# An attention and feed-forward layer on eight cores: the first feed-forward tile's gate and up products in the last two attention slots, a plain first pair, down-weight sums on VectorE

## The chip, the cores and the metric

One Trainium2 chip; the same program runs on eight of its cores, one batch element of 4096 tokens on each, with no exchange between them. The time is that of the slowest core, in device microseconds (us). The engines of a core are TensorE (PE, matmuls; PEld in the profile is its weight load), VectorE (DVE), ScalarE (ACT), GpSimd (POOL) and SyncE (SP, which issues the DMAs here). Each runs its instructions in program order and waits on semaphores.

## What is computed

Per core, x is 4096 x 1024 (f32):

```python
mixed = silu(causal_conv4(x @ W_qkv.T))          # 2048 channels: q, k (8 heads of 64), v (16 heads of 64)
z     = x @ W_z.T
beta  = sigmoid(x @ W_b.T);  g = -exp(A_log) * softplus(x @ W_a.T + dt_bias)
# per head, token by token:
S = S * exp(g_t);  delta = (v_t - S.T k_t) * beta_t;  S = S + outer(k_t, delta);  o_t = S.T q_t / 8
h = o * silu(z);  h = h * rsqrt(mean(h*h) + eps) * norm_weight
x1 = layernorm(x + h @ W_out.T)
# feed-forward: activations in 8 bits per row, weights in {-1, 0, 1} times one scale each
gate = silu(actq(x1) @ wq(w_gate).T);  up = actq(x1) @ wq(w_up).T        # 1024 -> 4096
out  = layernorm(x1 + actq(gate * up) @ wq(w_down).T)                    # 4096 -> 1024
# actq(x) = round(x * 127 / max|x|) * max|x| / 127,  wq(w) = clip(round(w / mean|w|), -1, 1) * mean|w|
```

## The kernel before

**Two phases.** There are NTT = 32 tiles of 128 tokens. Phase one (`*_phase1` on each engine) runs slots t = -3 to 33; slot t does the recurrence of tile t in chunk form and, around it, parts of the work of other tiles. Phase two (`*_ffn`) runs the feed-forward tiles 0 to 31.

**A slot.** The spine of `pe_slot` is six rounds of small 64 x 64 products (`pe_round`, in two halves), each copied out by `v_round` and `a_round` before the next, then `pe_PW`, `pe_PS`, `pe_KU` and `pe_MU`, with DVE's `v_W`, `v_U` (writes Ut), `v_S`, `v_t1` and last `v_O` (the output sum, which ends a slot here). Between these stand *units*: products of other tiles that use the two banks of PSUM in `Gp` in turn. They are the projections `qkv`, the convolution `conv`, the `z` projection, `E`, `QK`, `NT` and the output projection `OUT` of tile t - 1. `unit_order` lists them, and from it follows which bank each takes and whose emptying it waits for (`wait_bank_free`). Input projections run up to two groups ahead, so slots 29 to 31 have no `qkv` and `conv` left, and the last `z` (of tile 31) stands in slot 29.

**After a slot.** Tile p's output is gated by POOL (`pool_gate`), squared by ACT (`a_sq`), summed (`v_meansq`), taken to the power -0.5 by POOL, scaled (`v_hn`), transposed by DMA (`hnfm`), projected (`u_OUT`), added to x (`v_OUT`), normalised by ACT (`a_ln`) and stored to the DRAM tensor `x1s`. For tile 31 that runs in slots 32 and 33, which hold nothing else.

**Weights.** The three f32 feed-forward matrices stream through `wblk` in 96 blocks of 512 KB, read twice (absolute sum, then codes); `place(t, i)` puts six list entries in a slot and five from slot 26 on. DVE's share is `v_cap` (line 1242), ACT's `a_w`. The fp8 codes go to the DRAM tensor `w8s`. `sync_codes` loads the gate codes (wg8) in slot 30 and the up codes (wu8) in slot 31, two of eight pieces at a time, where the weights of the attention projections lay.

**Feed-forward.** For a tile t, `pe_gu` makes for each of eight chunks cc a gate and an up product (8 matmuls of 512 columns each, lines 1124 and 1131) in four banks, so it runs two chunks ahead of ACT's silu (line 1816) and DVE's `v_h` (product and scale, line 1486, and maximum, line 1491). In chunk 3 DVE also quantises the next tile (`v_xquant`, lines 1464 to 1477), whose transpose goes through `sync_xq`. After the chunks DVE sets the row scale (`v_hscale`, line 1501) and makes the 8-bit h (`v_hq`), and SP transposes it into A11 and A12 (even tile) or A21 and A22 (odd tile). Two tiles are a pair p, whose down product is a Strassen scheme of seven products M1 to M7 of 16 matmuls each (`down_mm`, line 1138) instead of eight: M5 after the odd tile, M3 behind chunk 0 of the next even tile, the other five (`pe_rest`) after that tile. The scheme needs five sums of down-weight quarters, made once by POOL at the start (`pool_wsum`, 40 operations of 128 x 1024 fp8, line 805), and sums of A by DVE. The last pair is plain: eight products (`pe_last_a`, `pe_last_b`).

## Time and profile before

| | us |
|---|---|
| three runs | 2743.98, 2801.93, 2743.33 (median 2743.98) |
| the profiled execution | 2751.01 |
| its spans by core | 2726.3 to 2749.5; the profile shows core 6, 2749.5 |
| PE busy | 2464.9 |
| DVE busy | 1854.7 |
| ACT busy | 1184.3 |
| POOL busy | 846.6 |

The mean granted clock of TensorE is 0.952 to 0.959 of 2.4 GHz on the eight cores. Busy time of PE contains overlap, since matmuls are pipelined. A releaser in square brackets is what ended an engine's idle time, and the number ahead of it is how long it was idle.

### The profile page before, as it was taken

How to read it: one execution, taken by the hardware profiler on the slowest of the kernel's cores; microseconds unless marked ns; L12 is line 12 of the kernel's file. 1: busy time of each engine (PE TensorE's matmuls, PEld its weight loads, DVE VectorE, ACT ScalarE, POOL GpSimd, SP SyncE). 2: the span in 40 equal slices, each digit the busy share in tenths (PEclk: the TensorE clock that was granted, in tenths of full speed). 3: DMA queues.
4: the chain of work that ended last, by engine and by line, in shares of the span. 5: the costliest groups of instructions: out<-in, count | busy, mean ns of one | idle time of the engine just before them, and what ended most of it. 6: DMA issues, size and time to landing. Idle time of an engine off the chain costs nothing.

```text
span 2749.5 us, 75507 instructions; the slowest of 8 cores (2726.3 to 2749.5 us)
## 1 busy us (share of the span) xinstructions
PE 2464.9 (90%) x28889; PEld 1426.2 (52%) x29014; DVE 1854.7 (67%) x3067; ACT 1184.3 (43%) x1684; POOL 846.6 (31%) x831
## 2 busy tenths in 40 slices
...
GB/s 173 141 132 116 126 137 106 154 154 119 146 141 118 140 154 124 151 148 94 199 119 115 62 70 77 76 82 72 82 63 59 83 78 73 84 70 74 54 62 69
DMA packets 333918, 295.48 MB, mean 107 GB/s; under 512 B 262016, under 2 KB 282624, under 8 KB 333056
## 3 DMA queue, kind: packets, MB, share of 16 engines
...
## 4 chain that ended last, share of the span: by engine, by line
PE 79%; DVE 8%; issue 7%; DMA 2%; ACT 1%; POOL 1%; DVEq 1%; POOLq 0%; SPq 0%; ACTq 0%
PE Fp L1131 16%; PE Fp L1124 15%; PE Fp L1138 12%; PE Gp L838 7%; PE Fp L993 5%; PE Gp L868 4%; PE Gp L855 4%; PE Gp L958 4%; PE Fp L1001 3%; PE Gp L910 3%; PE Gp L1138 2%; DVE x1t L1366 1%; DMA wblk<-w 1%; PE Fp L1031 1%; PE Fp L1051 1%
## 5 line engine op out<-in xcount | busy, mean ns | idle before, releaser
L1816 ACT ACTIVATE sil<-Fp,xsc 128x512 f32<-128x512 f32 x256 | 175.7, 687 | 822.9 <-PE Fp L1124 804.7
L1124 PE MATMUL Fp<-wg,xqfm 128*128 128x512 fp8e4 x2048 | 486.2, 380 | 21.8 <-DMA xqfm<-xq 20.8
L1131 PE MATMUL Fp<-wu,xqfm 128*128 128x512 fp8e4 x2048 | 487.3, 381 | 9.1 <-DVE h L1486 9.1
L820 POOL TENSOR_TENSOR lnvo<-lnvo,mhalf 128x1 f32<-128x1 f32 x32 | 18.1, 566 | 1179.8 <-DVE lnvo L1573 1179.8
L1486 DVE SCALAR_TENSOR_TENSOR h<-Fp,xsc,sil 128x512 f32<-128x512 f32 x256 | 191.7, 749 | 235.4 <-PE Fp L1131 232.4
L1124 PEld LDWEIGHTS Fp<-wg,xqfm 128*128 128x128 bf16 x2048 | 200.8, 98 | 265.7 <-issue 26.0
L1131 PEld LDWEIGHTS Fp<-wu,xqfm 128*128 128x128 bf16 x2048 | 200.9, 98 | 254.4 <-issue 15.4
L838 PE MATMUL Gp<-xfm,wqkvT 128*128 128x256 bf16 x2048 | 252.6, 277 | 21.0 <-DVE wqkvT L1216 13.5
L838 PEld LDWEIGHTS Gp<-xfm,wqkvT 128*128 128x128 bf16 x2048 | 193.5, 99 | 51.6 <-issue 22.1
L1799 ACT ACTIVATE h<-h,mgc,hsc 128x1024 f32<-128x1024 f32 x128 | 149.9, 1231 | 114.2 <-DVE hsc L1500 114.2
L1272 DVE CAST NY<-Fp 128x512 bf16<-128x512 f32 x192 | 131.8, 687 | 93.2 <-PE Fp L1001 93.1
L1491 DVE TENSOR_REDUCE hmx<-h 128x1 f32<-128x512 f32 x256 | 175.6, 686 | 26.8 <-DVE h L1486 0.5
L1655 ACT ACTIVATE Nt<-Fp 128x512 bf16<-128x512 f32 x256 | 149.3, 596 | 73.4 <-PE Fp L1001 71.6
L993 PEld LDWEIGHTS Fp<-NY,Nt 64*64 64x64 bf16 x4096 | 119.7, 111 | 114.1 <-issue 114.0
L1138 PE MATMUL Fp<-wd,A 128*128 128x512 fp8e4 x784 | 176.7, 379 | 1.0 <-DVE Mv L1543 1.0
L993 PE MATMUL Fp<-NY,Nt 64*64 64x128 bf16 (+1 forms) x4096 | 157.3, 218 | 20.5 <-DVE NY L1273 19.1
L1507 DVE TENSOR_SCALAR hq<-h 128x1024 bf16<-128x1024 f32 x128 | 101.6, 797 | 83.6 <-ACT h L1799 83.5
L855 PE MATMUL Gp<-raw,diag 128*128 128x256 bf16 x1024 | 140.9, 282 | 16.1 <-DVE Mt L1293 5.3
L958 PE MATMUL Gp<-woutT,hnfm 128*128 128x512 bf16 x449 | 119.5, 411 | 28.3 <-DMA hnfm<-hn 17.7
L868 PE MATMUL Gp<-wzT,xfm 128*128 128x512 bf16 x450 | 125.2, 426 | 15.0 <-issue 14.0
L1138 PEld LDWEIGHTS Fp<-wd,A 128*128 128x128 bf16 x784 | 76.6, 98 | 93.7 <-issue 4.5
L1273 DVE TENSOR_TENSOR NY<-Fp,NY 128x512 bf16<-128x512 f32 (+2 forms) x192 | 124.1, 647 | 0.0
(188 smaller groups left out, 4328.7 us busy)
## 6 DMA issues: line engine op xcount, KB each, us to landing
wblk<-w SPq DMA_DIRECT2D x192, 512.0 KB, 5.2
...
```

What stands on the lines that cost most here:

```text
L838: r = e.matmul(ps[:, o * 256:(o + 1) * 256], lhsT=wqkvT[:, c:c + 128], rhs=xf2(g, ic), start=(ic == 0), stop=(ic == 7))
L855: r = e.matmul(ps[:, o * 256:(o + 1) * 256], lhsT=diag[:, (oc * 4 + j) * 128:(oc * 4 + j + 1) * 128], rhs=raw[:, oc * 260 + 1 + j: oc * 26 ...
L868: r = e.matmul(gbank(u), lhsT=xf(tau, ic), rhs=wzT[:, zc * 4096 + ic * 512: zc * 4096 + (ic + 1) * 512], start=(ic == 0), stop=(ic == 7))
L958: r = e.matmul(gbank(u), lhsT=hnfm[:, m * 128:(m + 1) * 128], rhs=woutT[:, oc2 * 4096 + m * 512: oc2 * 4096 + (m + 1) * 512], start=(m == ...
L993: r = e.matmul(o, lhsT=n_t, rhs=mv, start=True, stop=True)
L1124: r = e.matmul(psg, lhsT=xqfm[:, xb + ic * 128: xb + (ic + 1) * 128], rhs=wg8[:, ic * INNER + cc * 512: ic * INNER + (cc + 1) * 512], star ...
L1131: r = e.matmul(psu, lhsT=xqfm[:, xb + ic * 128: xb + (ic + 1) * 128], rhs=wu8[:, ic * INNER + cc * 512: ic * INNER + (cc + 1) * 512], star ...
L1138: r = e.matmul(bank, lhsT=a[:, k * 128:(k + 1) * 128], rhs=b[:, k * 512:(k + 1) * 512], start=(first and k == 0), stop=(k == 15), skip_gro ...
L1486: e.scalar_tensor_tensor(out=h2[:, cc * 512:(cc + 1) * 512], in0=psu, scalar=xsc[:, 5 + 2 * (t % 2):6 + 2 * (t % 2)], in1=sil[:, (cc % 2) ...
L1491: e.tensor_reduce(out=hmx[:, cc:cc + 1], in_=h2[:, cc * 512:(cc + 1) * 512], axis=AX.X, op=ALU.max, apply_absolute_value=True).then_inc(s_ ...
L1799: e.activation(out=h2[:, q * 1024:(q + 1) * 1024], in_=h2[:, q * 1024:(q + 1) * 1024], func=AF.Identity, scale=hsc[:, 2:3], bias=mgc[:, 0: ...
L1816: e.activation(out=sil[:, (cc % 2) * 512:(cc % 2) * 512 + 512], in_=psg, func=AF.Silu, scale=xsc[:, 4 + 2 * (t % 2):5 + 2 * (t % 2)]).then ...
```

## The change

1. *Tile 0 moves forward.* `unit_order` and the engines' slots get 16 more units: gate and up products of feed-forward tile 0, four of each in slot 30 and four of each in slot 31 (`gate_cc`, `up_cc`). ACT's silu (`a_gate0`) and DVE's h and maximum (`v_h0`) stand in the slots too, and DVE quantises tile 0 at the end of the rounds of slot 29 and scales tile 0's h and quantises tile 1 there in slot 31. `pe_ffn` begins with tile 1.
2. *Codes and z earlier.* `z` of tile 31 stands earlier in slot 29 (`last_z`); all gate and up codes load in slot 29; `place` gives six blocks to every slot. Buffers are laid out anew in SBUF, so that those of tile 0 lie where attention is done first.
3. *The end of attention moves back.* What followed slot 31 for tile 31 stands between chunks of feed-forward tile 1 (`v_end_of_attention`, `a_sq`, `a_ln`, and the output projection behind chunk 5). Tile 1 waits for the last output sum, since its banks are Fp's.
4. *The first pair is plain*: 64 matmuls after tile 1 (`pe_first_a`) and 64 after tile 2 (`pe_first_b`).
5. *Weight sums on DVE* (`v_wsums`): the same 40 operations, two behind each `v_h` of tiles 2 and 3 and one in tile 4. POOL has none.
6. *The tail*: the last pair's sums and normalisation in the order tile 30, tile 31, each as soon as its data are there.

```diff
     def z_tiles(t):
-        return [0, 1] if t == -1 else [t + 2] if 0 <= t < NTT - 2 else []
+        return [0, 1] if t == -1 else [t + 2] if 0 <= t < NTT - 3 else []
+
+    def gate_cc(t, pos):
+        if t == NTT - 2:
+            return {"conv0": [0], "z0": [1], "conv1": [2], "z1": [3]}.get(pos, [])
+        if t == NTT - 1:
+            return {"qkv0": [4], "E1": [5], "kvk": [6], "z0": [7]}.get(pos, [])
+        return []
+
+    def up_cc(t, pos):
+        if t == NTT - 2:
+            return {"qkv1": [0], "qkv2": [1], "conv2": [2], "qkv3": [3]}.get(pos, [])
+        if t == NTT - 1:
+            return {"E0": [4], "conv0": [5], "qkv1": [6], "qkv2": [7]}.get(pos, [])
+        return []
+
+    def last_z(t, pos):
+        return [NTT - 1] if t == NTT - 3 and pos in ("conv0", "qkv1") else []
 
     def place(t, i):
-        if t < 26:
-            return (t + 1) * 6 + i
-        return 162 + (t - 26) * 5 + i if i < 5 else None
+        return (t + 1) * 6 + i
...
     def sync_codes(e, t, i):
-        if t < NTT - 2 or t >= NTT or i >= 4:
-            return
-        m = t - (NTT - 2)
+        if t != NTT - 3 or i == 1:
+            return
+        m = 0 if i == 0 else 1
         if i == 0:
-            wait_codes_stored(e, m)
+            wait_codes_stored(e, 0)
             wait_filled(e, ("conv", NTT - 4, 3))
+            e.wait_ge(s_halo, 8 * NG)
+            e.wait_ge(s_x1s[0], 16)
+            e.dma_start(out=sil[:], in_=x1_d[0:128, :]).then_inc(s_x1[0], 16)
+        elif i == 2:
+            wait_codes_stored(e, 1)
             wait_filled(e, ("z", NTT - 1, 1))
-        for c in (2 * i, 2 * i + 1):
+        for c in {0: range(8), 2: range(4), 3: range(4, 8)}[i]:
...
     def sync_ffn(e):
...
+        sync_x1store(e, NTT - 2)
+        e.wait_ge(s_mu, NTT)
+        e.wait_ge(s_sf, 2 * NTT)
+        sync_wd(e, 1)
+        for q in range(4):
+            sync_hq(e, 0, q)
+        sync_wd(e, 3)
+        sync_hnfm(e, NTT - 1)
+        sync_x1g(e, 2)
+        sync_wd(e, 0)
+        sync_wd(e, 2)
...
     def pool_ffn(e):
-        for n in range(4):
-            e.wait_ge(s_wdl[n], 16)
-        pool_wsum(e, wdsum6, wd11, wd12, ALU.add)
-        pool_wsum(e, wd12, wd12, wd22, ALU.subtract)
-        pool_wsum(e, wdsum1, wd11, wd22, ALU.add)
-        pool_wsum(e, wdsum7, wd21, wd22, ALU.add)
-        pool_wsum(e, wd21, wd21, wd11, ALU.subtract)
...
+    def pe_first_a(e):
...
+        down_mm(e, psolA, A11, wd12, True)
+        down_mm(e, psolA, A12, wd22, False).then_inc(s_f[12], 1)
+        down_mm(e, psolB, A11, wd11, True)
+        down_mm(e, psolB, A12, wd21, False).then_inc(s_f[11], 1)
...
     def pe_ffn(e):
-        e.wait_ge(s_w8l[0], 128)
-        e.wait_ge(s_w8l[1], 128)
-        for t in range(NTT):
+        for t in range(1, NTT):
             p = t // 2
             e.wait_ge(s_xqf[t % 2], 16 * (p + 1))
             for cc in range(8):
                 pe_gu(e, t, cc)
-                if t % 2 == 0 and p >= 1 and cc == 0:
+                if t == 1 and cc == 5:
+                    u_OUT(e, NTT - 1, 0)
+                    u_OUT(e, NTT - 1, 1)
+                if t % 2 == 0 and p >= 2 and cc == 0:
                     pe_M3(e, p - 1)
-            if t == NTT - 1:
+            if t == 1:
+                pe_first_a(e)
+            elif t == 2:
+                pe_first_b(e)
+            elif t == NTT - 1:
                 pe_last_a(e, p)
                 pe_last_b(e, p)
...
+    def v_wsum(e, c, out, a, b, op):
+        r = e.tensor_tensor(out=out[:, c * 1024:(c + 1) * 1024], in0=a[:, c * 1024:(c + 1) * 1024],
+                            in1=b[:, c * 1024:(c + 1) * 1024], op=op, saturate=False)
+        if c == 7:
+            r.then_inc(s_ws, 1)
+
+    def v_wsums(e, t, cc):
...
+        if t == 2:
+            v_wsum(e, cc, wdsum1, wd11, wd22, ALU.add)
+            v_wsum(e, cc, wdsum6, wd11, wd12, ALU.add)
...
+        if t == 3:
+            v_wsum(e, cc, wd12, wd12, wd22, ALU.subtract)
+            v_wsum(e, cc, wdsum7, wd21, wd22, ALU.add)
+        if t == 4:
+            v_wsum(e, cc, wd21, wd21, wd11, ALU.subtract)
```

On TensorE, slot 31 before, its rounds and what follows up to the first `pe_PW`. Lines 993 and 1001 are the two halves' round products; nothing else stands among them:

```order
L993 MATMUL Fp<-NY,Nt 64x128 x16
L1001 MATMUL Fp<-Nt,NY 64x64 x16
L993 MATMUL Fp<-NY,Nt 64x128 x16
L1001 MATMUL Fp<-Nt,NY 64x64 x16
L993 MATMUL Fp<-NY,Nt 64x48 x16
L1001 MATMUL Fp<-Nt,NY 64x32 x16
L993 MATMUL Fp<-NY,Nt 64x48 x16
L1001 MATMUL Fp<-Nt,NY 64x32 x16
L993 MATMUL Fp<-NY,NtL 64x32 x32
L1015 MATMUL Fp<-NY,KL 64x64 x16
```

The same stretch of slot 31 in the changed kernel, where lines 1085 and 1093 are the rounds, 1037 a gate unit and 1049 an up unit of tile 0:

```order
L1037 MATMUL Gp<-wg,xqfm 128x512 x8
L1085 MATMUL Fp<-NY,Nt 64x128 x16
L1093 MATMUL Fp<-Nt,NY 64x64 x16
L1049 MATMUL Gp<-wu,xqfm 128x512 x8
L1085 MATMUL Fp<-NY,Nt 64x128 x16
L1093 MATMUL Fp<-Nt,NY 64x64 x16
L1037 MATMUL Gp<-wg,xqfm 128x512 x8
L1085 MATMUL Fp<-NY,Nt 64x128 x16
L1093 MATMUL Fp<-Nt,NY 64x64 x16
L1049 MATMUL Gp<-wu,xqfm 128x512 x8
L1085 MATMUL Fp<-NY,Nt 64x48 x16
L1093 MATMUL Fp<-Nt,NY 64x32 x16
```

A unit of eight wide matmuls now stands ahead of every half round from the first to the fifth.

On VectorE, chunks 6 and 7 of feed-forward tile 3 before, with the sum of A11 and A12 (line 1511) and the scale steps:

```order
L1486 SCALAR_TENSOR_TENSOR h<-Fp,xsc,sil 128x512
L1491 TENSOR_REDUCE hmx<-h 128x1
L1511 TENSOR_TENSOR A<-A 128x2048
L1486 SCALAR_TENSOR_TENSOR h<-Fp,xsc,sil 128x512
L1491 TENSOR_REDUCE hmx<-h 128x1
L1496 TENSOR_REDUCE hsc<-hmx 128x1
```

The same chunks in the changed kernel (line 1676 is the weight sum):

```order
L1649 SCALAR_TENSOR_TENSOR h<-Fp,xsc,sil 128x512
L1654 TENSOR_REDUCE hmx<-h 128x1
L1676 TENSOR_TENSOR wd<-wd 128x1024
L1676 TENSOR_TENSOR wdsum<-wd 128x1024
L1698 TENSOR_TENSOR A<-A 128x2048
L1649 SCALAR_TENSOR_TENSOR h<-Fp,xsc,sil 128x512
L1654 TENSOR_REDUCE hmx<-h 128x1
L1676 TENSOR_TENSOR wd<-wd 128x1024
L1676 TENSOR_TENSOR wdsum<-wd 128x1024
L1659 TENSOR_REDUCE hsc<-hmx 128x1
```

Two fp8 operations stand behind each pair of h and maximum, and ahead of the sum for which M5 waits.

## Rows read from the trace of the kernel before

**Rows 1.** The page's header.
```profile
span 2749.5 us, 75507 instructions; the slowest of 8 cores (2726.3 to 2749.5 us)
```

**Rows 2.** Table by stretch: slots 28 to 31, gap, tiles 0, 1, 4, 5.
```profile
core 6: us, PE busy (x) PEld busy (x) DVE busy (x) ACT busy (x) POOL busy (x), PEclk, DMA share, GB/s
1242.55:1283.87 41.32, 34.90 (x716) 25.13 (x720) 32.66 (x57) 25.91 (x37) 23.70 (x24) 0.96 0.40 114
1283.87:1329.58 45.71, 27.21 (x608) 18.62 (x612) 33.61 (x53) 20.86 (x28) 21.24 (x17) 0.81 0.47 143
1329.58:1370.80 41.22, 25.32 (x594) 18.56 (x596) 30.34 (x53) 16.99 (x22) 16.50 (x13) 0.71 0.61 216
1370.80:1406.37 35.57, 22.25 (x510) 17.73 (x512) 27.23 (x46) 13.31 (x17) 11.82 (x10) 0.65 0.48 161
1406.37:1447.58 41.21, 5.88 (x16) 2.13 (x18) 10.15 (x19) 3.43 (x3) 6.51 (x6) 0.54 0.25 69
1447.58:1481.52 33.94, 33.08 (x140) 14.29 (x141) 18.16 (x26) 6.78 (x9) 19.37 (x10) 0.92 0.62 192
1481.52:1520.92 39.40, 31.15 (x130) 13.02 (x128) 31.73 (x33) 9.90 (x12) 39.40 (x19) 0.91 0.24 47
...
1637.33:1682.10 44.77, 44.77 (x209) 20.28 (x208) 28.32 (x51) 10.14 (x12) 1.10 (x2) 1.00 0.33 89
1682.10:1716.76 34.66, 34.66 (x163) 15.71 (x161) 22.75 (x37) 10.51 (x13) 0.00 (x0) 1.00 0.25 54
```

**Rows 3.** Timeline of the gap: start us, us, engine line op [idle before, releaser].
```profile
1406.37 1.23 DVE L1340 TENSOR_TENSOR OW<-Fp,OW 128x1024 f32<-128x1024 f32 x1
...
1440.85 1.22 DVE L1464 TENSOR_REDUCE xsc<-x1g 128x1 f32<-128x1024 f32 x1 [11.80 <-DMA x1g<-x1s]
...
1443.95 0.69 DVE L1477 TENSOR_SCALAR xq<-x1g 128x1024 bf16<-128x1024 f32 x1
...
1447.58 3.57 PE L1124 MATMUL Fp<-wg,xqfm 128*128 128x512 fp8e4 x8 [20.80 <-DMA xqfm<-xq]
```

**Rows 4.** Timeline, start of the feed-forward part: down-weight loads, POOL's sums.
```profile
1446.78 9.24 SPq L600 DMA_DIRECT2D wd<-w8s  x4
...
1462.15 16.65 POOL L805 TENSOR_TENSOR wdsum<-wd 128x1024 fp8e4<-128x1024 fp8e4 x8 [32.08 <-DMA wd<-w8s]
...
1468.24 2.35 DVE L1472 TENSOR_SCALAR x1g<-x1g,xsc 128x1024 f32<-128x1024 f32 x1
```

**Rows 5.** Timeline of tile 4's last chunks and tile 5's first gate product.
```profile
1629.49 1.89 PE L1131 MATMUL Fp<-wu,xqfm 128*128 128x512 fp8e4 x8
...
1630.29 3.49 DVE L1511 TENSOR_TENSOR A<-A 128x2048 bf16<-128x2048 bf16 x3
1631.22 1.89 PE L1124 MATMUL Fp<-wg,xqfm 128*128 128x512 fp8e4 x8
...
1633.69 0.75 DVE L1486 SCALAR_TENSOR_TENSOR h<-Fp,xsc,sil 128x512 f32<-128x512 f32 x1
...
1635.15 0.74 DVE L1486 SCALAR_TENSOR_TENSOR h<-Fp,xsc,sil 128x512 f32<-128x512 f32 x1
...
1651.94 1.89 PE L1124 MATMUL Fp<-wg,xqfm 128*128 128x512 fp8e4 x8
```

**Rows 6.** Timeline of DVE around the last round, slots 28 and 31.
```profile
1266.52 0.42 DVE L1277 TENSOR_TENSOR NY<-Fp,NY 128x256 bf16<-128x256 f32 x1
...
1271.83 1.28 DVE L1315 TENSOR_TENSOR Ut<-Fp,OW 64x512 bf16<-64x512 f32 x2 [1.60 <-PE Fp L1031]
...
1390.25 0.42 DVE L1277 TENSOR_TENSOR NY<-Fp,NY 128x256 bf16<-128x256 f32 x1 [0.65 <-PE Fp L993]
...
1391.71 0.74 DVE L1242 TENSOR_SCALAR wblk<-wblk,srep 128x1024 f32<-128x1024 f32 x1
...
1394.07 1.28 DVE L1315 TENSOR_TENSOR Ut<-Fp,OW 64x512 bf16<-64x512 f32 x2 [1.01 <-PE Fp L1031]
```

**Rows 7.** Timeline of the tail: last down sum, last normalisation.
```profile
2740.07 0.75 DVE L1537 SCALAR_TENSOR_TENSOR ot<-Gp,hsc,ot 128x512 f32<-128x512 f32 x1 [6.16 <-PE Gp L1138]
...
2745.62 0.81 DVE L1579 TENSOR_SCALAR ot<-ot,lnvo 128x1024 f32<-128x1024 f32 x1 [0.52 <-POOL lnvo L820]
```

More of the change, by code:

```diff
@@ L253, in build_nc @@
     sgs = sA("sgs", [128, 100], F32)
-    wblk = [sA("wblk%d" % i, [128, 1024], F32) for i in range(5)]
-    w8o = [sA("w8o%d" % i, [128, 1024], F8) for i in range(3)]
     esA.close()
@@ L264, in build_nc @@
     wu8 = sB("wu8", [128, 8 * INNER], F8)
+    sil = sB("sil", [128, 2 * 512], F32)
+    xq = sB("xq", [128, 1024], BF16)
+    xqfm0 = sB("xqfm0", [128, 1024], BF16)
+    xsc = sB("xsc", [128, 8], F32)
+    hsc = sB("hsc", [128, 8], F32)
+    hmx = sB("hmx", [128, 16], F32)
+    h2 = sB("h2", [128, 4096], F32)
+    x1g0 = sB("x1g0", [128, 1024], F32)
+    A21 = sB("A21", [128, 2048], BF16)
+    hq = sB("hq", [128, 4096], BF16)
+    A11 = sB("A11", [128, 2048], BF16)
+    A12 = sB("A12", [128, 2048], BF16)
+    x1g1 = sB("x1g1", [128, 1024], F32)
+    xqfm1 = sB("xqfm1", [128, 1024], BF16)
+    bst = [sB("bsto%d" % i, [128, 12], F32) for i in range(2)]
+    lnv = [sB("lnvo%d" % i, [128, 8], F32) for i in range(2)]
+    gap = sB("gap", [128, 216], F32)
     wd11 = sB("wd11", [128, 8192], F8)
```

498 lines of the change are left out of this document (332 added, 166 removed).

## The prediction

> **What bounds the kernel now.** The profile's header gives a span of 2749.5 us for the slowest core [rows 1]. Engine shares over two unlike phases say little, so the table by stretch comes next, cut at each slot's last VectorE (DVE) operation [rows 2]. Three regimes show. In the feed-forward part, tiles 4 and 5 take 44.77 and 34.66 us, PE is busy for all of both at a clock of 1.00, and DVE has 16.4 and 11.9 us to spare: there TensorE's (PE's) matmuls are the price. In attention slot 28, an ordinary one, PE has 34.9 of 41.3 us, DVE 32.7. In slots 29, 30 and 31 the projections of further tiles have run out, PE works 27.2, 25.3 and 22.3 us at a granted clock of 0.81, 0.71 and 0.65 (a mix of the levels 2.4 and 1.2 GHz), and the slots still take 45.7, 41.2 and 35.6 us, since a chain of small products and DVE copies sets them. Between the phases lie 41.21 us with 5.9 us of matmuls. The timeline of that gap [rows 3] shows a single thread: output sum of tile 31 at 1406.37, its gating, transpose and output projection, a store and a load back, a quantisation from 1440.85 to 1444.64, and one more transpose, until the first gate matmul at 1447.58. Last come rows of the feed-forward start [rows 4] and of its steady state [rows 5].
>
> **The sum.** It is made against the profiled execution, 2751.0 us; the median of the runs is 7.0 us lower, and I move the difference onto the median. Time is counted from E, the start of the last attention tile's output sum (1406.37). Before, the first matmul of tile 5 stands at 1651.94 [rows 5], 245.6 us after E, and all later tiles keep their matmuls, their waits and their VectorE work. So I ask when tile 5 starts in the changed kernel, how much later E comes, and what the tail saves.
>
> *From E to tile 5.* Eight feed-forward matmuls start 1.73 us before the next eight [rows 5], so a chunk (gate and up) is 3.45 us, a tile of eight chunks 27.6, and a product of sixteen matmuls 3.45. Tile 1 starts at E+1.4, behind the output sum (1.23 us) and its signal. After six chunks, at 22.1, come the 16 matmuls of the last output projection. They need the transpose that SyncE (SP) now issues behind the store of tile 30 (normalised by ScalarE after two silus, about 9), one down-weight load, four transposes and a second load, at 2.3 us of issue for a load (9.24 for four) [rows 4]: it lands near 24, so PE stands about 2 us. Then 3.45 for the projection, two chunks, and the 64 matmuls of `pe_first_a`, 13.8: tile 2 starts at E+48.3.
>
> From here VectorE sets the pace, because of the 40 down-weight sums. No row of before has an fp8 operation on VectorE. The nearest rows bound it: a bf16 sum of 2048 elements comes every 1.14 us (three in 3.49) [rows 5], so 1024 elements cost 0.6 if fp8 is packed in the same way and 1.14 if it isn't; GpSimd (POOL) took 2.1 (eight in 16.65) [rows 4], which is the far end. I take 1.14, the cost of one element per cycle, because every f32 row of 512 elements on VectorE (0.69) is on that line and only 16-bit ones run below it. The Trainium skill (VectorE: DVE Perf Modes, What auto-detection actually checks) keeps the packed two-source mode for tensors that are all 16-bit; by it the sum would go by 1.14, not by 0.6, and the trace agrees in that only bf16 rows are packed.
>
> An h and its maximum take 1.46 us (1633.69 to 1635.15) [rows 5]. So a chunk costs VectorE 1.46 + 2.28 = 3.75 us in tiles 2 and 3, more than PE's 3.45, and one quantisation of 3.8 us [rows 3] comes on top in each tile. PE runs two chunks ahead, so it waits only for h of chunk 5 before the last up product. In tile 2, h of chunk 0 is at 51.8, of chunk 5 at 51.8 + 18.8 + 3.8 = 74.4; tile 2's products end at 76.9 (1 us lost) and the 64 of `pe_first_b` at 90.7. VectorE meanwhile ends its chunks at 85.6, scales and requantises until 91.6 and closes pair 0 until 97.3, so tile 3's first h is 3 us late. With two normalisations (1.7) its chunk 5 is at 121.6 and its last product ends at 124.3 instead of 118.3. M5 then waits for the sum of A11 and A12, queued behind chunk 6's two weight sums: 130.5 instead of 124.3. M5 ends at 134.0. In tile 4 (one sum per chunk) M3 waits 0.8 us for the copy of M5; gate and up end at 165.8, and M2 at 169.3. M1 waits for the fifth weight sum, whose last piece follows chunk 7 on VectorE, at 173.8: 4.6 us. Four more products: tile 5 starts at E+187.6. **Gain 245.6 - 187.6 = 58.0 us**. It is made of 39.8 us of gap, and of tile 0's 27.6 less what the plain pair and the moved projection add; the stalls stay alike, about 20 us on each side. Before they came from POOL's sums: a VectorE scaling of 0.75 us took 2.35 beside them [rows 4], and tiles 0 and 1 took 33.9 and 39.4 us [rows 2].
>
> *The slots.* Sixteen units of 1.73 us go into slots 30 and 31, 13.8 us of matmuls each, where before PE stood idle 15.9 and 13.3 us. In slot 30 they stand where slot 28 has its projections, so the slot becomes an ordinary one (41.3 us) with four h/maximum pairs of 1.46 us extra on VectorE. Two of these fall between the last round and Ut, where slot 28 takes 5.3 us (1266.52 to 1271.83) [rows 6]; I price the slot 3.0 us longer. In slot 31 the eight units stand between the rounds, which took 19.5 us to the last one (1370.80 to 1390.25), at half clock and partly idle. Hidden altogether they cost 0, bare 13.8; I take 6: slot 28, at full clock and with about 9 us of units between the same rounds, is there after 24.0 us (1242.55 to 1266.52), some 3.5 of them for score products that slot 31 has not, and 24.0 - 3.5 + 4.8 is 25.3. Behind the rounds the scale (0.8) and tile 1's quantisation (3.8) now stand ahead of Ut, where 3.8 us passed before with 1 us idle: 3.3 more. At full clock the rest is 1 us shorter. Slot 31: +8.3. Slot 29 gets the first quantisation (3.8) but loses a z product at half clock between PW0 and PW1: -0.5. The weight stream makes six blocks in slots 26 to 28, not five, at 0.74 us each [rows 6]: +2.2. **Slots: +13.0 us.**
>
> The 8 MB of gate and up codes all load in slot 29. They are costed at nothing: SP issues the gate codes while it would wait for tile 27's store anyway, and slot 30 of before carried 216 GB/s for 41 us with the same six weight loads landing in 7 us. If that cover went, the weight roundings on VectorE would wait, at most some 5 us.
>
> The moved quantisation in slot 29 runs beside a POOL operation of 2.1 us, and its two scalings are of the sort that took 2.35 instead of 0.75 [rows 4]; that is 1 us within the -0.5. By the row both scalings may be caught, 3.2 us. The Trainium skill (SBUF — State Buffer, SBUF: two separate sides) has the port pair of these engines as an exclusive lock, held for a whole instruction; by it only what is left of the one POOL operation is lost, at most 2.1.
>
> *The tail.* The last store now holds tile 31 alone, and its normalisation no longer waits for tile 30's, which was the last to start, at 2745.62 [rows 7], 5.5 us after the last down sum; three short steps and one scaling take 3: **-2.5 us.**
>
> Together 58.0 + 2.5 - 13.0 = **47.5 us**: 2703.5 against the profiled 2751.0, and against the median 2743.98 - 47.5 = 2696.5; I say 2697.
>
> **The rivals.**
> 1. *The fp8 sums are packed.* For it: bf16 sums are. Against: fp8 is no 16-bit type. The chunk is then 2.66 us, under PE's 3.45; the 17 us lost in tiles 2 to 4 shrink to 2: 2682.
> 2. *The products are hidden in the slots.* For it: 15.9 and 13.3 us of idle PE, and the low clock that the filling may lift. Against: they stand ahead of rounds in program order. Slots +3 instead of +13: 2687.
> 3. *The products lie bare on the slots' chain.* For it: TensorE is in order, and the chain sets the slots. Slot 31 +15.6, slot 30 +10, the rest as above: 27, so 2711.
> 4. *Slower.* Each of the 16 units stands bare with its VectorE pair, 16 x (1.73 + 1.46) = 51.0, and the two quantisations (7.6) and the added roundings (2.2) too: 60.8 against 60.5 saved, 2744. Beyond 3.2 us for a unit it decides for slower. Against it: slot 28 hides as many units.
> 5. *The sums cost POOL's 2.1 us.* A chunk is 5.7 us; tiles 2 and 3 lose about 15 us more each and tile 4 six: 2733.
>
> **How the numbers follow.** My forecast, 2697 within about 10 us, gets 0.50, rival 1 0.12, rival 2 0.14, rival 3 0.14, rival 4 0.04, rival 5 0.06. Of all that, 1 and 2 lie below 2689 (2% faster, which is about what a measurement of this kernel can tell), and a fifth of the forecast's own share: 0.36 faster. Rival 4 is slower by over 2% only where it doubles: 0.02. The rest, 0.62, is within 2%. The range goes down to rival 1 with a little slack, 2676, and up past rival 3, 2720.
>
> **What would show it.** Right: the fp8 sums at 1.1 to 1.25 us each on VectorE; tile 1's first gate matmul within 2 us of the last attention sum; slot 30 near 44 and slot 31 near 44 us at a clock above 0.9; PE waiting for VectorE in tile 3 and M5, and for the fifth sum at M1; tile 5 about 188 us after E; 34.66 and 44.77 us alternating from there. Wrong: sums near 0.6 or 2.1 us; slot 31 under 38 or over 50 us; a wait for the codes or for tile 0's transpose in slot 30; tile 1 held by its own transpose.

## The result and the profile after

The changed kernel takes 2702.64 us (median, 2699.98 to 2704.67), the kernel before 2743.87 us in the same comparison: a ratio of 0.985, 95% interval 0.983 to 0.987. The forecast was 2697 us: the gain is 41 us where 47.5 were forecast. The ratios here and below leave out executions in which the cores of one die ran slower at a lower clock, the medians do not, and in one experiment too few were left for a ratio.

The page's header and the table by stretch of the changed kernel (as [rows 1, 2]): slots 28 to 31, then tile 1, tile 2, tile 3, tile 4, each with the products behind it. The shown core is another one than before.

```profile
span 2701.7 us, 75503 instructions; the slowest of 8 cores (2684.4 to 2701.7 us)
```

```profile
core 4: us, PE busy (x) PEld busy (x) DVE busy (x) ACT busy (x) POOL busy (x), PEclk, DMA share, GB/s
...
1235.71:1276.03 40.32, 34.44 (x716) 24.86 (x720) 33.46 (x58) 26.25 (x38) 24.40 (x25) 0.96 0.44 133
1276.03:1323.23 47.20, 29.20 (x608) 19.40 (x612) 38.64 (x60) 19.84 (x26) 22.15 (x18) 0.73 0.98 289
1323.23:1366.93 43.70, 39.05 (x669) 22.18 (x668) 35.51 (x60) 23.57 (x30) 16.20 (x13) 0.90 0.38 113
1366.93:1408.30 41.37, 32.19 (x566) 19.03 (x568) 33.28 (x61) 15.30 (x21) 11.81 (x10) 0.86 0.24 68
1408.30:1452.63 44.33, 35.44 (x143) 15.11 (x145) 22.61 (x32) 8.29 (x11) 6.76 (x6) 0.86 0.72 172
1452.63:1508.91 56.28, 55.58 (x258) 24.91 (x257) 42.44 (x63) 15.10 (x17) 0.00 (x0) 1.00 0.26 61
1508.91:1552.37 43.46, 33.44 (x146) 14.12 (x144) 40.30 (x57) 6.54 (x10) 1.10 (x2) 0.92 0.32 86
1552.37:1606.85 54.48, 50.20 (x226) 22.30 (x225) 39.10 (x56) 14.16 (x17) 0.00 (x0) 0.97 0.23 44
```

The row of the gap (41 us at 5.9 us of PE) is gone. Slots 30 and 31 carry 39.1 and 32.2 us of PE work at a clock of 0.90 and 0.86 (0.71 and 0.65 before), in little more time. VectorE is busy in 40.3 of 43.5 us of the stretch of tile 3, and PE waits for it there: it is the bound.

The cores differ by several us in any one slot, so I read each distance on all eight cores and give medians. E is the start of tile 31's output sum, as in the prediction.

| median of 8 cores, us | before | changed | forecast for the change |
|---|---|---|---|
| slots 26 to 28, sum | 122.6 | 124.0 | +2.2 |
| slot 29 | 43.9 | 47.6 | -0.5 |
| slot 30 | 40.0 | 44.3 | +3.0 |
| slot 31 | 35.9 | 40.5 | +8.3 |
| E to tile 2 | | 55.4 | E+48.3 |
| E to tile 5 | 244.9 | 197.1 | E+187.6 |
| last down sum to the end (shown core) | 9.4 | 6.7 | -2.5 |

Slots 26 to 31 +13.9 (243.5 to 257.3), feed-forward start -47.8, tail -2.7: 36.6 us. The spans (mean of the two dies' medians, 2734.2 and 2691.6) differ by 42.6. Of the 6.0 us between, 3.5 lie ahead of slot 26, which begins at 1147.0 before and 1143.5 here; in the later profiles, none of which changes anything there, it begins between 1142.1 and 1151.0, so that is spread and no effect. The rest is left over because medians of parts need not add up. From tile 5 to the end every core takes 1097.5 to 1097.6 us before and 1094.8 to 1094.9 here, which is the tail's gain and nothing else.

The gap's timeline (as [rows 3]) shows the largest miss. Tile 31's `hn` is ready at 1423.06 (its VectorE operation starts at 1421.83 and takes 1.23), and SP issues its transpose only at 1431.94:

```profile
1408.30 1.23 DVE L1481 TENSOR_TENSOR OW<-Fp,OW 128x1024 f32<-128x1024 f32 x1
1409.67 3.57 PE L1234 MATMUL Fp<-wg,xqfm 128*128 128x512 fp8e4 x8 [4.49 <-DVE OW L1481]
...
1419.16 0.32 SPq L560 DMA_DIRECT2D x1s<-x1t  x1
1419.63 0.38 SPq L659 DMA_DIRECT2D wd<-w8s  x1
1420.11 11.04 SPq L654 DMA_TRANSPOSE A<-hq  x4
...
1431.21 0.57 SPq L659 DMA_DIRECT2D wd<-w8s  x1
1431.94 4.93 SPq L567 DMA_TRANSPOSE hnfm<-hn  x1
...
1440.23 5.66 PE L1025 MATMUL Gp<-woutT,hnfm 128*128 128x512 bf16 x15 [7.52 <-DMA hnfm<-hn]
```

Four transposes behind a 1 MB load hold SP for 11.04 us, the first of them alone for 6.88 (8.4 to 9.0 and 4.1 to 4.7 on the other cores):

```profile
1420.11 6.88 SPq L654 DMA_TRANSPOSE A<-hq  x1
```

The transpose of `hn` stands 4.93 us behind a second load, PE waits 7.52 us, and the matmuls behind the wait go at the low clock (5.66 us; the same row has 3.40 us in an experiment below without the wait). This core is the worst of the eight: over all of them PE waits 3.2 to 7.5 us here, 5.4 in the median, and the projection takes 5.3. The first row of matmuls above is slow too, 3.57 us for eight where 1.89 is usual: behind its wait of 4.49 us the second chunk starts at E+6.3 to 7.0, not at E+4.8.

Later rows: a pair of fp8 sums on VectorE, PE's waits in tile 3 and at M5 and M1, and tile 5's first product:

```profile
1471.76 2.35 DVE L1676 TENSOR_TENSOR wdsum<-wd 128x1024 fp8e4<-128x1024 fp8e4 x2
...
1535.57 1.89 PE L1241 MATMUL Fp<-wu,xqfm 128*128 128x512 fp8e4 x8 [3.69 <-DVE h L1649]
...
1547.30 5.23 PE L1248 MATMUL Fp<-wd,A 128*128 128x512 fp8e4 x16 [6.13 <-DVE A L1698]
...
1591.35 5.30 PE L1248 MATMUL Gp<-wdsum,A 128*128 128x512 fp8e4 x16 [4.29 <-DVE wd L1676]
...
1606.85 1.46 PE L1234 MATMUL Fp<-wg,xqfm 128*128 128x512 fp8e4 x6
```

The waits stand where they were forecast. Their sizes differ: 3.69 us in tile 3 where the prediction had 6.0, and at M5 6.13 on this core and 3.8 to 6.1 on the eight, where it had 6.2. Behind two of them sixteen matmuls take 5.23 and 5.30 us, where sixteen without a wait (M2) take 3.62. The tail (as [rows 7]), 2.9 us from the last sum to the last normalisation where 5.6 passed before:

```profile
2694.98 0.75 DVE L1726 SCALAR_TENSOR_TENSOR ot<-Gp,hsc,ot 128x512 f32<-128x512 f32 x1 [5.36 <-PE Gp L1248]
...
2697.87 0.81 DVE L1771 TENSOR_SCALAR ot<-ot,lnvo 128x1024 f32<-128x1024 f32 x1 [0.80 <-POOL lnvo L883]
```

### The profile page after: what moved, and what is told of

Its sections match the earlier page's. It is cut to its first block, busy times and chain, and to the rows that moved or that the text cites. A ratio compares the mean times of both kernels' runs of the same rounds, so it can differ in the third digit from the quotient of the medians.

```text
span 2701.7 us, 75503 instructions; the slowest of 8 cores (2684.4 to 2701.7 us)
## 1 busy us (share of the span) xinstructions
PE 2459.2 (91%) x28905; PEld 1418.9 (53%) x29030; DVE 1862.4 (69%) x3098; ACT 1182.4 (44%) x1683; POOL 762.7 (28%) x791
## 4 chain that ended last, share of the span: by engine, by line
PE 79%; DVE 9%; issue 7%; DMA 2%; ACT 1%; DVEq 1%; SPq 0%; POOL 0%; POOLq 0%; ACTq 0%
PE Fp L1234 15%; PE Fp L1241 15%; PE Fp L1248 12%; PE Gp L905 7%; PE Fp L1085 6%; PE Gp L935 4%; PE Gp L922 4%; PE Gp L1025 4%; PE Gp L1248 3%; PE Gp L977 3%; PE Fp L1093 3%; DVE x1t L1507 1%; DMA wblk<-w 1%; PE Fp L1123 1%; DVE OW L1481 1%
## 5 line engine op out<-in xcount | busy, mean ns | idle before, releaser
L2069 ACT ACTIVATE sil<-Fp,xsc 128x512 f32<-128x512 f32 x248 | 170.2, 686 | 823.3 <-PE Fp L1234 811.2
L1234 PE MATMUL Fp<-wg,xqfm 128*128 128x512 fp8e4 x1984 | 470.4, 380 | 4.5 <-DVE OW L1481 4.5
L1241 PE MATMUL Fp<-wu,xqfm 128*128 128x512 fp8e4 x1984 | 469.2, 379 | 4.6 <-DVE h L1649 4.3
L1649 DVE SCALAR_TENSOR_TENSOR h<-Fp,xsc,sil 128x512 f32<-128x512 f32 x248 | 185.5, 748 | 212.9 <-PE Fp L1241 210.1
L1241 PEld LDWEIGHTS Fp<-wu,xqfm 128*128 128x128 bf16 x1984 | 193.9, 98 | 240.7 <-issue 8.6
L1234 PEld LDWEIGHTS Fp<-wg,xqfm 128*128 128x128 bf16 x1984 | 194.3, 98 | 239.4 <-issue 6.2
L1654 DVE TENSOR_REDUCE hmx<-h 128x1 f32<-128x512 f32 x248 | 170.0, 685 | 25.9 <-DVE h L1649 0.5
L1672 DVE TENSOR_SCALAR hq<-h 128x1024 bf16<-128x1024 f32 x128 | 90.3, 707 | 85.4 <-ACT h L2049 85.4
L1908 ACT ACTIVATE qkvs<-Gp 128x512 bf16<-128x512 f32 x128 | 76.4, 597 | 113.6 <-PE Gp L922 113.0
```

The lines of the kernel that those rows point to most:

```text
L1234: r = e.matmul(psg, lhsT=xqfm[t % 2][:, ic * 128:(ic + 1) * 128], rhs=wg8[:, ic * INNER + cc * 512: ic * INNER + (cc + 1) * 512], start=(i ...
L1241: r = e.matmul(psu, lhsT=xqfm[t % 2][:, ic * 128:(ic + 1) * 128], rhs=wu8[:, ic * INNER + cc * 512: ic * INNER + (cc + 1) * 512], start=(i ...
L1649: e.scalar_tensor_tensor(out=h2[:, cc * 512:(cc + 1) * 512], in0=psu, scalar=xsc[:, 5 + 2 * (t % 2):6 + 2 * (t % 2)], in1=sil[:, (cc % 2) ...
L1654: e.tensor_reduce(out=hmx[:, cc:cc + 1], in_=h2[:, cc * 512:(cc + 1) * 512], axis=AX.X, op=ALU.max, apply_absolute_value=True).then_inc(s_ ...
L2069: e.activation(out=sil[:, (cc % 2) * 512:(cc % 2) * 512 + 512], in_=psg, func=AF.Silu, scale=xsc[:, 4 + 2 * (t % 2):5 + 2 * (t % 2)]).then ...
```

## The experiments

Each edits the changed kernel, which was also timed again beside the last ones. They ran on three chips, where the kernel before took 2747 to 2752 us (2743.87 above), so ratios and distances compare from one run to the next, and medians only roughly.

> The changed kernel itself, as a yardstick for the runs beside it on this chip: a ratio near 0.985 to the kernel before. Over the cores, tile 2 at about E+55, tile 5 at about E+197; slots 29, 30 and 31 near 47.6, 43.7 and 40.

2704.38 us, ratio 0.9845 (0.980 to 0.989); tile 2 at E+52.9, tile 5 at E+194.7, slots 29 to 31 at 47.6, 43.7 and 40.5. So E+197 carries about 2.4 us of spread, all of it ahead of tile 2. The slots spread too: in the runs whose edits leave them alone slots 26 to 28 take 123.4 to 125.9 us, slot 29 takes 47.2 to 47.9, slot 30 takes 42.9 to 45.5, slot 31 takes 39.6 to 40.5, and slots 26 to 31 together 254.4 to 258.4.

**The wait for tile 31's transpose.**

```diff
         e.wait_ge(s_sf, 2 * NTT)
-        sync_wd(e, 1)
         for q in range(4):
             sync_hq(e, 0, q)
-        sync_wd(e, 3)
         sync_hnfm(e, NTT - 1)
+        sync_wd(e, 1)
+        sync_wd(e, 3)
```

> The changed kernel with one edit: SyncE issues tile 0's four transposes and tile 31's transpose of hn before the first two down-weight loads, not between them. Theory A (in the changed kernel the transposes queue behind the 1 MB loads, 11.04 us of issue for four, and hold the last output projection, 7.52 us of PE wait): the four transposes take about 5 us, hnfm lands before PE has ended chunk 5 of tile 1, PE waits under 1 us there, and the projection's 16 matmuls go at full clock (3.45 instead of 5.66): tile 2 starts about E+48 instead of E+56 (median of the cores), tile 5 about 8 to 9 us earlier: about 2694 us. Theory B (the gain is given back, since VectorE sets the pace of tiles 2 to 4 and the weight sums now wait for later loads): tile 2 starts earlier, but tile 5 moves by under 3 us: 2700 to 2703 us.

2707.56 us, ratio 0.9854 (0.982 to 0.989): no gain. Its timeline, from SP's issues to the first pair's products:

```profile
1416.70 5.70 SPq L654 DMA_TRANSPOSE A<-hq  x4
1422.56 1.24 SPq L567 DMA_TRANSPOSE hnfm<-hn  x1
1423.85 1.98 SPq L659 DMA_DIRECT2D wd<-w8s  x2
...
1429.78 3.40 PE L1025 MATMUL Gp<-woutT,hnfm 128*128 128x512 bf16 x15
1430.36 6.07 SPq L659 DMA_DIRECT2D wd<-w8s  x2
...
1444.50 15.66 PE L1248 MATMUL Fp<-wd,A 128*128 128x512 fp8e4 x64 [4.41 <-DMA wd<-w8s]
```

The wait for the transposed `hn` is gone and its products go at full clock, as Theory A has it. But `pe_first_a` waits for all four quarters of the down weights, now loaded last: 4.41 us (3.5 to 7.8 on the eight cores), and on most cores slow matmuls behind (here 15.66 for 13.8). Tile 2 stays at E+55.5, tile 5 at E+196.0. Neither theory had this: the gain is given back, but ahead of tile 2 and to a load. The next run takes that wait apart.

```diff
     def pe_first_a(e):
-        for n in range(4):
-            e.wait_ge(s_wdl[n], 16)
...
+        e.wait_ge(s_wdl[1], 16)
         down_mm(e, psolA, A11, wd12, True)
+        e.wait_ge(s_wdl[3], 16)
         down_mm(e, psolA, A12, wd22, False).then_inc(s_f[12], 1)
```

(and the same for `wd11` and `wd21`).

> The run with the transposes issued first, and one more edit: the first pair's 64 plain products wait for each down-weight quarter just ahead of the 16 products that read it, and no longer for all four ahead of the first. In the run before it the wait for the transposed hn (7.52 us) had gone, and one of 4.41 us for the last down-weight load stood in its place, with slow matmuls behind it. Theory A (the time sits in these two waits and the low clock after them): no wait over 1 us between E and tile 2, which starts about E+49 instead of E+55.5, tile 5 at about E+190 against 197.1, if VectorE's pace in tiles 2 to 4 lets it through: 6 to 7 us less in all. Theory B (VectorE sets the pace, it gets its data no sooner): tile 2 starts at E+49, tile 5 moves by under 3 us.

2698.41 us, ratio 0.9831 (0.980 to 0.986). The 64 products stand without a wait:

```profile
1438.94 13.98 PE L1248 MATMUL Fp<-wd,A 128*128 128x512 fp8e4 x64
1452.75 1.89 PE L1234 MATMUL Fp<-wg,xqfm 128*128 128x512 fp8e4 x8
```

Tile 2 starts at E+47.9 (forecast by the prediction for the changed kernel: 48.3), tile 5 at E+190.0, 7.1 us earlier than in the changed kernel (4.7 against its second profile). Theory A: the miss ahead of tile 2 is this queue, and what it costs comes through to tile 5.

**The weight sums.** First their price: each sum cut to 64 columns.

```diff
-        r = e.tensor_tensor(out=out[:, c * 1024:(c + 1) * 1024], in0=a[:, c * 1024:(c + 1) * 1024],
-                            in1=b[:, c * 1024:(c + 1) * 1024], op=op, saturate=False)
+        r = e.tensor_tensor(out=out[:, c * 1024:c * 1024 + 64], in0=a[:, c * 1024:c * 1024 + 64],
+                            in1=b[:, c * 1024:c * 1024 + 64], op=op, saturate=False)
```

> The changed kernel, with the 40 down-weight sums of tiles 2 to 4 cut to 64 columns each (the three sum matrices are left out of the computation, and products M1, M6 and M7 read plain down weights; every matmul still runs). It prices the sums on VectorE. Theory of the prediction (a chunk costs VectorE 3.75 us against PE's 3.45, plus a quantisation a tile, and the fifth sum holds M1): 40 x 1.05 us leave VectorE, the waits of PE in tile 3 (3.7), at M5 (6.1) and at M1 (4.3) go, with the slow matmuls behind them; tile 5 starts 14 to 18 us nearer to tile 2: about 2687 us. Rival (the time in tiles 2 to 4 is the quantisations' and the down sums' own, and the weight sums lie beside PE): under 5 us, 2698 us or more.

2691.84 us, ratio 0.9796 (0.976 to 0.984). From tile 2 to tile 5 it takes 120.9 us, where the matmuls alone are 120.8 (three tiles of 27.6, 13.8, seven products of 3.45). The changed kernel takes 141.7: the 40 sums cost 21 us, more than the 14 to 18 expected, and are all of the stall. Then their place:

```diff
     def pool_ffn(e):
+        for n in range(4):
+            e.wait_ge(s_wdl[n], 16)
+        e.wait_ge(s_x1s[1], 16 * (NTT // 2))
+        pool_wsum(e, wdsum1, wd11, wd22, ALU.add)
+        pool_wsum(e, wdsum6, wd11, wd12, ALU.add)
+        pool_wsum(e, wdsum7, wd21, wd22, ALU.add)
+        e.wait_ge(s_f[22], 1)
+        pool_post(e, 0)
+        pool_wsum(e, wd12, wd12, wd22, ALU.subtract)
+        pool_wsum(e, wd21, wd21, wd11, ALU.subtract)
```

(with `v_wsums` gone from VectorE, and M3 waiting for the fourth sum, no longer the third).

> The changed kernel with the 40 down-weight sums put back on GpSimd, behind the arrival of the down weights (24 of them before the first pair's plain products end, 16 after), and nothing else changed. Theory A (sums on either engine cost alike, about 20 us on each side, since a GpSimd sum of 2.1 us slows VectorE's work beside it): 2698 to 2708 us, with PE waits of the same 14 to 20 us in sum in tiles 1 to 4 and VectorE scalings of 2 us and more beside the sums. Theory B (moving them to VectorE gained time of its own): slower than 2712 us. Theory C (it cost time: 83 us of GpSimd work fit beside 150 us of PE work): faster, 2690 us or less.

2696.13 us, ratio 0.9819 (0.976 to 0.987); tile 2 at E+54.9, tile 5 at E+183.2. The stretch between is 128.3 us: 7.5 us of stall against 21. The time itself lies between the ranges of Theories A and C; the stretch decides for C, since A wanted 14 to 20 us of waits. The prediction's sentence that the stalls stay alike on either engine falls. Why they cost so little shows in the last run with this edit (under "Both gains together"): first its groups of GpSimd's sums (count, busy us, mean ns, idle before), then the timeline of VectorE beside them in tile 2, then two groups of VectorE's operations over the 89 us in which the sums run.

```profile
L887 POOL TENSOR_TENSOR wdsum<-wd 128x1024 fp8e4<-128x1024 fp8e4 x24 | 49.8, 2115 | 15.2 <-DMA x1s<-x1t 15.2
L887 POOL TENSOR_TENSOR wd<-wd 128x1024 fp8e4<-128x1024 fp8e4 x16 | 35.7, 2264 | 0.0
```

```profile
1471.73 0.75 DVE L1667 SCALAR_TENSOR_TENSOR h<-Fp,xsc,sil 128x512 f32<-128x512 f32 x1 [1.91 <-PE Fp L1257]
1472.58 0.69 DVE L1672 TENSOR_REDUCE hmx<-h 128x1 f32<-128x512 f32 x1
1473.36 1.22 DVE L1645 TENSOR_REDUCE xsc<-x1g 128x1 f32<-128x1024 f32 x1
...
1477.28 2.42 DVE L1653 TENSOR_SCALAR x1g<-x1g,xsc 128x1024 f32<-128x1024 f32 x1
1479.87 2.23 DVE L1658 TENSOR_SCALAR xq<-x1g 128x1024 bf16<-128x1024 f32 x1 [0.17 <-DVE x1g L1653]
1482.02 0.74 DVE L1667 SCALAR_TENSOR_TENSOR h<-Fp,xsc,sil 128x512 f32<-128x512 f32 x1
```

```profile
L1690 DVE TENSOR_SCALAR hq<-h 128x1024 bf16<-128x1024 f32 x8 | 17.3, 2217 | 0.4 <-ACT h L2044 0.4
L1667 DVE SCALAR_TENSOR_TENSOR h<-Fp,xsc,sil 128x512 f32<-128x512 f32 x16 | 11.9, 747 | 14.3 <-PE Fp L1257 13.7 <-issue 0.4
```

The h products and maxima, sixteen a tile, keep their 0.75 and 0.69 us beside the sums. What waits for one are the two scalings of each quantisation (0.75 to 2.42, 0.69 to 2.23), the four that make the 8-bit h after a tile (0.69 later in this trace, 2.22 here), and some of the row-scale steps. The Trainium skill (SBUF — State Buffer, SBUF: two separate sides) has the lock between the two engines apply to VectorE operations in a two-port mode or with two SBUF inputs; the rows agree, since h has one input in PSUM. Summed over the 89 us, VectorE's operations are some 27 us longer than the same ones later in this trace; the 40 sums at 1.13 us would be 45 us of its work.

**The order within VectorE**, with the sums left there (on top of the run with quarters waited for apart).

```diff
+                if t % 2 == 1 and p >= 1 and cc == 6:
+                    v_sum5(e, p)
                 v_wsums(e, t, cc)
...
-        if t == 4:
-            v_wsum(e, cc, wd21, wd21, wd11, ALU.subtract)
+        if t == 4 and cc < 4:
+            v_wsum(e, 2 * cc, wd21, wd21, wd11, ALU.subtract)
+            v_wsum(e, 2 * cc + 1, wd21, wd21, wd11, ALU.subtract)
```

> The run with the four quarters waited for apart (tile 5 at E+190.0, PE waits of 4.7 us at M5 and 4.3 us at M1), and two moves in VectorE's order: in tile 3 the sum of A11 and A12 stands ahead of chunk 6's two weight sums, and in tile 4 the eight weight sums come two a chunk behind chunks 0 to 3, not one a chunk behind all eight. All 40 sums stay on VectorE. Theory A (PE waits for what is queued behind the sums, as the prediction has it): the wait at M5 falls by 2.3 us or more, the one at M1 to under 1 us, some slow matmuls go with them, tile 5 at E+183 to E+185. Theory B (VectorE is simply full, the waits move to the h products): tile 5 moves by under 2 us.

No ratio; its profiled execution took 2688.92 us. PE's waits from the start of tile 1 on:

```profile
PE Fp L1241 <- DVE h L1651: 5.6, 3, 3.7
PE Fp L1234 <- DVE OW L1483: 4.5, 1, 4.5
PE Fp L1248 <- DVE A L1701: 2.4, 1, 2.4
PE Fp L1248 <- ACT M5s L2059: 2.3, 1, 2.3
```

The wait at M5 falls from 4.7 to 2.4 us, the one at M1 (4.3) is gone, and new ones stand at M3 (2.3 us, for ScalarE's copy of M5) and in tile 4 (h had 4.3 us in two waits before this edit, 5.6 in three now). Tile 5 is at E+183.4, 6.6 us earlier with the same work on VectorE. Theory A: what is queued ahead of the awaited sum sets these waits.

**Both gains together.** GpSimd's sums with the transposes first and quarters waited for apart.

> Both edits together: weight sums on GpSimd (there tile 5 started at E+183.2 against E+197.1), transposes first and the four quarters waited for apart. If the two gains are of different places they add: tile 2 at about E+49, tile 5 at E+176 to 178, about 2682 us where the kernel before takes 2744, a ratio near 0.977. If GpSimd's sums, which begin with the last quarter's arrival, slow VectorE in tile 1 more once they start earlier, tile 5 stays at E+181 or later.

2687.51 us, ratio 0.980 (0.978 to 0.982); tile 2 at E+47.9, tile 5 at E+176.4. The gains add. And once more beside the changed kernel:

> The kernel with weight sums on GpSimd, transposes first and quarters waited for apart, again, timed beside the changed kernel on one chip: tile 5 at E+176.4 against E+197, so about 20 us less in all, 0.75%: a ratio near 0.978 to the kernel before where the changed kernel has 0.985.

2686.71 us against 2704.38 for the changed kernel on that chip, 17.7 us less where about 20 were expected; ratio 0.976 (0.971 to 0.982); tile 5 at E+178.1. This version is faster than both kernels.

**The slots.** The 16 units with one matmul of eight, in `u_gate` and `u_up`:

```diff
-            for ic in range(8):
+            for ic in range(1):
```

> The changed kernel with each of tile 0's 16 gate and up units in the last two slots cut from eight matmuls to the first one (7/8 of tile 0's gate and up products are left out); the silus, the h products and the maxima stay. It prices TensorE's part of the units in slots 30 and 31, 12.1 us of matmuls a slot. Theory of the prediction (mostly hidden, some 6 of 13.8 us bare in slot 31, little in slot 30): slot 31 about 4 to 6 us shorter than the changed kernel's 40.5 (median of the cores), slot 30 0 to 2 us shorter than its 44.3, and the granted clock back near 0.7: about 2697 us. Rival (units bare on the slots' chain): 10 to 12 us less in each slot, 2680 us. Rival (VectorE's pairs and the quantisation are the whole price): neither slot moves by over 1 us, 2702 us.

Slot 31 takes 37.7 us, slot 30 42.6. Read on one core, slots 30 and 31:

```profile
1326.95:1370.22 43.27, 29.68 (x613) 19.16 (x612) 37.01 (x61) 23.39 (x30) 16.11 (x13) 0.76 0.43 115
1370.22:1407.87 37.65, 23.09 (x519) 16.37 (x519) 32.96 (x61) 14.97 (x21) 11.83 (x10) 0.77 0.26 76
```

Of 24.2 us of matmuls taken away only about 2 to 6 come back, given the spread of the slots: 1.9 to 2.8 in slot 31, 0.3 to 2.9 in slot 30. The rest was hidden. The clock rises with the units (0.77 without, 0.86 to 0.91 with them), which may be a part of it. What the slots keep above the kernel before, 1.8 and 2.6 us, is left to VectorE's pairs, the quantisation and the one matmul of each unit; no run took these out. The whole time (2717.89, ratio 0.9875, 0.980 to 0.995) says nothing finer. For slot 29, three runs. First the codes in column halves, the second halves in slot 30:

```diff
     def sync_codes(e, t, i):
+        if t == NTT - 2 and i in (2, 3):
+            load_codes(e, i - 2, 1)
...
-        for c in {0: range(8), 2: range(4), 3: range(4, 8)}[i]:
...
+        load_codes(e, m, 0)
```

> The changed kernel with the gate and up codes loaded in halves: the columns of chunks 0 to 3 (4 MB) in slot 29, those of chunks 4 to 7 (4 MB) in slot 30, which had 113 GB/s. In the changed kernel slot 29 takes 47.6 us (median of the cores) against 43.9 before, at 289 GB/s. Theory A (8 MB in one slot, though SyncE's transposes of that slot take 12.69 us of issue for two behind them, is covered, as the prediction priced it): slot 29 moves by under 0.5 us. Theory B (the loads delay weight blocks or transposes that the slot's chain needs): slot 29 falls by 2 to 3.5 us and slot 30 grows by less.

Slot 29 at 47.4, slot 30 at 42.8; 2703.85 us, ratio 0.986 (0.983 to 0.989). Theory A: 4 MB less in slot 29 change nothing, the code loads are covered. Next the quantisation (`n` is 64 for tiles 0 and 1):

```diff
-        e.tensor_reduce(out=xsc[:, 0:1], in_=src[:], axis=AX.X, op=ALU.max, apply_absolute_value=True)
+        e.tensor_reduce(out=xsc[:, 0:1], in_=src[:, 0:n], axis=AX.X, op=ALU.max, apply_absolute_value=True)
...
-        e.tensor_scalar(out=src[:], in0=src[:], scalar1=xsc[:, 2:3], scalar2=MAGIC, op0=ALU.mult,
+        e.tensor_scalar(out=src[:, 0:n], in0=src[:, 0:n], scalar1=xsc[:, 2:3], scalar2=MAGIC, op0=ALU.mult,
```

> The changed kernel with the maximum and the first scaling of tile 0's and tile 1's quantisation cut from 1024 to 64 columns (their scales and codes are not the reference's): 1.22 + 0.75 us become about 0.2, so 1.8 us less of VectorE in slot 29 and in slot 31. Theory A (the quantisation stands bare on the chain between the last round and Ut, as the trace shows it in slot 29 with 5.1 us in one row of operations): slots 29 and 31 each fall by 1.4 to 2 us, to about 46 and 39. Theory B (it is covered, and slot 29's 3.7 us come from elsewhere): under 0.5 us each.

Slots 29 and 31 at 47.2 and 39.3, slot 30 at 45.5 (2707.13 us, ratio 0.987). Neither falls as Theory A has it. From the last round to Ut both do fall, from 7.9 to 6.0 us and from 6.2 to 4.7; in slot 31 the way from Ut to the end grows by 1.1 us in its place, and in slot 29 the rounds take 28.8 us where the other runs have 27.5 to 28.7. VectorE's timeline in slot 29, core 6:

```profile
1311.48 0.69 DVE L1641 TENSOR_SCALAR xq<-sil 128x1024 bf16<-128x1024 f32 x1 [0.46 <-DVE sil L1636]
1312.09 0.69 DVE L1448 COPY OW<-Fp 128x512 f32<-128x512 f32 x1
1312.69 2.01 DVE L1383 TENSOR_SCALAR wblk<-wblk,srep 128x1024 f32<-128x1024 f32 x1
```

The second scaling runs at its bare 0.69 us (2.07 on the changed kernel's shown core), and the weight scaling two operations later takes 2.01 us (0.74 there). Which of the three scalings is caught by the GpSimd operation differs from core to core, though: one is (2.0 us or more) on six and on all eight cores in the changed kernel's two profiles, and still on six here, five times the weight scaling. So the shorter quantisation does not get rid of this wait. Last the z units:

```diff
-        return [0, 1] if t == -1 else [t + 2] if 0 <= t < NTT - 3 else []
+        return [0, 1] if t == -1 else [t + 2] if 0 <= t < NTT - 2 else []
...
     def last_z(t, pos):
-        return [NTT - 1] if t == NTT - 3 and pos in ("conv0", "qkv1") else []
+        return []
```

(and the up codes' loads behind the second of them).

> The changed kernel with tile 31's two z units back at their old places late in slot 29, and the up codes' loads behind the second of them. In the changed kernel a VectorE copy in slot 29's third round starts 1.4 us later than in the kernel before, behind a z unit and its place. Theory A (the moved z units hold the rounds): slot 29 falls from 47.6 by 1 to 2 us; slot 30 may grow, if its first up unit then waits for codes. Theory B (the sixth weight block and the quantisation are all of slot 29's 3.7 us): slot 29 within 0.5 us.

Slot 29 at 46.1, 1.5 us less: Theory A. Slot 30 takes 45.6, as in the run before, whose edit leaves it alone, so nothing can be said of it; the whole stays (2705.8 us, ratio 0.984, 0.977 to 0.991). So 1.5 of slot 29's 3.7 us are the moved z units. The other 2.2 were not settled; the sixth weight block and the quantisation, the two other things added there, weren't taken out whole.

## Why the prediction came out as it did

**E to tile 5 (58.0 forecast, 47.8 measured).** The walk's step "it lands near 24, so PE stands about 2 us" failed. It priced the loads and transposes ahead of `hnfm` by the 2.3 us of issue that a load took with no transpose behind it [rows 4]. Here the transposes stood behind the loads: on the shown core PE starts the projection at E+31.9, waits 7.52 us and loses 2.26 more at the low clock. Tile 2 came 7.1 us late (4.6 in the second profile), which over the eight cores is made, roughly, of 5.4 us of wait, 1.8 in the slow projection and 2.0 in tile 1's slow first chunk, less the 2 that the walk had as a wait. The run with the quarters waited for apart has tile 2 at E+47.9 against the walk's 48.3, and that is luck in part: it has no wait there, and the slow first chunk, which the walk had at full clock, takes its place.

From tile 2 to tile 5 the walk had 139.3 us and the changed kernel took 141.7. The fp8 sum (1.14 forecast, 1.13 us a sum) and the wait at M1 (4.6, measured 4.29) were as worked out. The closeness of the whole is luck again: the walk has 18.5 us of waits and no slow matmul, while the shown core has 14.7 us of waits and 4.9 of slow matmuls, 1.6 of them in M5 and 1.7 in M1; other cores have up to 8. Rivals 1 and 5 fell with the sum's 1.13 us. The reason given for 1.14 was wider than the rows: "only 16-bit ones run below it" holds for the two-source operations, but f32 scalings of 1024 elements, with one source, took 0.69 and 0.74 us [rows 3, 6].

**The stalls' cause before.** "The stalls stay alike, about 20 us on each side" held for the changed kernel (21). But it was laid to GpSimd's sums as such, and the runs show that GpSimd's sums cost 7.5 us once the first pair is plain and nobody waits for them. The sums' move to VectorE alone loses 13.4 us (141.7 less 128.3). That the plain first pair is what makes room for them is likely, but no run has the one without the other.

**The slots (+13.0 forecast, +13.9 measured).** The sum came out, within its spread, and its parts did not: that is luck. Slot 31 was priced 3.7 us too dear, and not in its rounds. Medians of the eight cores have 19.1 us from its start to the last round before and 24.7 here, +5.6 where 6 were forecast. (The matmuls are only 1.9 to 2.8 of these, by the run that cut them.) From the last round to Ut it is +2.3, where 3.3 were forecast, and from Ut to the end 12.5 before and 9.7 here, -2.9, where the walk had -1. The rows show what the walk missed. Before, to be read with [rows 6]:

```profile
1394.65 3.19 PE L958 MATMUL Gp<-woutT,hnfm 128*128 128x512 bf16 x7 [0.33 <-issue]
1397.78 0.88 PE L1051 MATMUL Fp<-Ut,KB 64*64 64x64 bf16 x16
```

The changed kernel, core 4:

```profile
1396.44 3.19 PE L1025 MATMUL Gp<-woutT,hnfm 128*128 128x512 bf16 x7 [0.33 <-issue]
1398.58 1.28 DVE L1456 TENSOR_TENSOR Ut<-Fp,OW 64x512 bf16<-64x512 f32 x2
1399.56 1.02 PE L1143 MATMUL Fp<-Ut,KB 64*64 64x64 bf16 x16
```

Before, the output projection stands between Ut (1394.07) and the products that read it, 3.7 us later. Now VectorE's quantisation puts Ut off, PE makes the projection in the meantime, and the products follow Ut after 1.0 us. So nothing of the scale and the quantisation ahead of Ut shows in slot 31's length: from the last round to its end it takes 16.6 us before and 15.8 here. (The run with the short quantisation shows it from the other side: Ut comes earlier, and the way behind it grows.)

Slots 26 to 28 grew by 1.4, not 2.2, and slot 30 came 1.3 above, both within their spread. Slot 29 was priced 4.2 too cheap: the step "loses a z product at half clock" counted the z units as a gain, and their new place costs 1.5 us. Rivals 2 and 3 (slots +3, and +27) lay further off than the forecast. Rival 4 fell: a unit with its pair costs well under 1 us.

**Codes at nothing, tail 2.5.** Held: no effect of splitting the loads, and 2.7 us.

So 10.2 us of the forecast gain from E to tile 5 failed: 7.1 ahead of tile 2, 2.4 from there to tile 5, and 0.7 because the median core before (244.9) was that much quicker than the shown one (245.6). What separates the medians (41.2 us) from the sum of the parts (36.6), 4.6 us to which no run gives a cause, went the other way and hid half of it.
